# Three attention projections joined with their score cores, with early loads of the first stacks

### Which function is being tuned?

```python
x = x + attn0(norm(x))            # causal; q, k, v = silu(x @ W.T); q and k rescaled per head
x = x + xattn0(norm(x), ctx)      # q from x, k and v from ctx, with bq, bk, bv; padding mask
x = x + moe(norm(x))              # top-1 gated experts
x = x + ret(norm(x))              # running mean of sigmoids, two layer norms, FFN
x = x + xattn1(norm(x), ctx)      # as xattn0, no mask
x = x + bitlinear(norm(x))

def attention(q, k, v, scale):    # per batch and head
    scores = q @ k.T * scale      # 512 x 512
    p = softmax(masked(scores))
    return (p @ v) @ Wo + bo
```

### Which lines change?

A projection and its core are now in one block. The stacks of batch 0 (`qs0`, `ks0`) and the first mask for q have memory of their own, beside that of the projection, and `load_first` loads them from the queue of SP ahead of the stores of the last two batches. Everything that reuses memory of the projection (the stacks of batch 1, values, probabilities) waits for the projection's last stores (`stored`); TensorE waits for the last evictions of the PSUM banks (`plain`, `late`). Semaphores get fixed ranges, and their clearing moves into the projections. The bias columns are read contiguously as `bqk` and brought into the order of the features by a product with a 0/1 matrix `swap`; the DRAM copy is gone. For core 1, GpSimd's start has another order: the ones of the k mask and the `zero` tile come after the first `parts`.

```diff
-def phase_project(k, tag, w, ctx_dram=None):
+def phase_project(k, tag, w, block, load_first, ctx_dram=None):
...
-                    sp.wait_ge(k.columns_kept, 16 * len(k.columns))
-                    for j, (s, m) in enumerate(QK4):
-                        src = k.columns[tag][s].rearrange("(h e) -> e h", e=HD)[m * (HD // 2):(m + 1) * (HD // 2), :]
-                        sp.dma_start(small[:, j:j + 1], src, allow_slow_non_contiguous=True).then_inc(s_w, 16)
+                sp.dma_start(bqk[:, :], w["bqk"]).then_inc(s_w, 16)
                 sp.dma_start(bv[:, :], over_partitions(w["bv"])).then_inc(s_w, 16)
             sp.wait_ge(s_ones, 2)
-                for it, par, b in batches(sp):
+            for it, par, b, _, left in unrolled(sp):
+                if left == 1:
+                    sp.wait_ge(s_st[0], 80)
+                    load_first(sp)
...
+                pe.wait_ge(s_swap, 5)
+                for to in range(KC):
+                    for m in range(KC):
+                        last = nc.tensor.matmul(ps[5][:, 2 * to:2 * to + 2], swap[:, m, to, :],
+                                                bqk[:, :].rearrange("p (s m) -> p m s", m=KC)[:, m, :], start=(m == 0), stop=(m == KC - 1))
+                last.then_inc(s_swap, 1)
...
+                act.wait_ge(s_swap, 6)
+                nc.scalar.activation(small[:, :].rearrange("p (s m) -> p m s", m=KC), ps[5][:, 0:4].rearrange("p (m s) -> p m s", s=2),
+                                     ACT.Copy).then_inc(s_swap, 1)
...
+                if p == 0 and not own:
+                    dve.wait_ge(s_swap, 1)
+                    for m in range(KC):
+                        for to in range(KC):
+                            nc.vector.tensor_copy(swap[:, m, to, :].rearrange("p (e h) -> p e h", h=H)[:, :, 8 * m:8 * m + 8],
+                                                  k.ident[:, :].rearrange("p (h e) -> p e h", e=HD)[:, 8 * to:8 * to + 8, :]).then_inc(s_swap, 1)
...
-def phase_core(k, tag, scale, follow, causal=False, mask=None, clear=False):
+def phase_core(k, tag, scale, project, follow, causal=False, mask=None, clear=False):
...
+        def load_first(eng):
+            if mask is not None:
+                eng.dma_start(raw_q0[:, :, :], mask[0][0].rearrange("(i p) t -> p i t", p=P)).then_inc(s_raw0, 16)
+            for half in range(2):
+                for r, n in REPS:
+                    src = k.split[0, 0, 0:n, :, half * 8:half * 8 + 8, :].rearrange("c e h t -> (c e) (h t)")
+                    eng.dma_start(qs0[r * HD:(r + n) * HD, half * 8:half * 8 + 8, :].rearrange("e h t -> e (h t)"), src).then_inc(s_ld0, 16)
+                for r, n in REPS:
+                    src = k.split[0, 1, 3 - n:3, :, half * 8:half * 8 + 8, :].rearrange("c e h t -> (c e) (h t)")
+                    eng.dma_start(ks0[r * HD:(r + n) * HD, half * 8:half * 8 + 8, :].rearrange("e h t -> e (h t)"), src).then_inc(s_ld0, 16)
+
+        with nc.Block() as block:
+            before_core = project(block, load_first)
...
             @block.sync
             def _(sp):
-                load_q(sp, 0, 0, 0, 4, s_ld0[0])
+                for done in before_core["stored"]:
+                    sp.wait_ge(*done)
+                sp.wait_ge(k.cleared, CLEARED[tag])
                 if mask is not None:
-                    load_mask(0, 0)
-                load_q(sp, 0, 0, 4, 8, s_ld0[1])
+                    sp.dma_start(raw_k[0][:, :, :], mask[1][0].rearrange("(i p) t -> p i t", p=P)).then_inc(s_raw0, 16)
                 load_values(0, 0)
-                for q in range(2, QUADS):
-                    load_q(sp, 0, 0, 4 * q, 4 * q + 4, s_ld0[q])
...
                 def start():
+                    pe.wait_ge(k.cleared, CLEARED[tag])
                     pe.wait_ge(s_const, CONSTS)
+                    pe.wait_ge(s_ld0, 2 * 16 * LOADS)
+                    for done in before_core["plain"]:
+                        pe.wait_ge(*done)
                     for u in range(AHEAD):
-                        if u % QUNITS == 0:
-                            pe.wait_ge(s_ld0[u // QUNITS], 16 * LOADS)
                         scores(u, 0, 0, True)
...
                 start()
+                for done in before_core["late"]:
+                    pe.wait_ge(*done)
```

More of the change, by code:

```diff
@@ L42 @@
 ALLX = (0, 1)
-SEM_BASE, SEM_BANK = 99, 68
+SEM_BASE, SEMS = 99, 141
+PROJ_SEMS = (0, 45)
+SEM_AT = dict(start=(140, 1), proj0=(0, 55), core0=(55, 45), out0=(100, 40), proj1=(0, 45), core1=(45, 50), route=(95, 46), moe=(0, 45),
+              ret=(89, 52), proj2=(0, 45), core2=(45, 44), bit=(89, 52))
 class Phase:
@@ L55, in __init__ @@
         self.ctx, self.sems = ExitStack(), {}
[L56 to L59, removed]
+        self.low, self.most = SEM_AT[tag]
     def __enter__(self):
@@ L78, in sem @@
         if name not in self.sems:
[L79 to L80 removed]
+            assert len(self.sems) < self.most, self.tag
+            self.sems[name] = self.ctx.enter_context(self.nc.semaphore(f"{self.tag}_{name}", num=SEM_BASE + self.low + len(self.sems)))
         return self.sems[name]
@@ new lines, in phase_project, with _ @@
+        w_all = 16 * 5
+        @block.sync
+        def _(sp):
+            for dst, src in ((wq, w["q"]), (wk, w["k"]), (wv, w["v"])):
+                sp.dma_start(dst[:, :, :], rows(src)).then_inc(s_w, 16)
+            if own:
+                sp.wait_ge(s_same, 1)
+                for s in range(2):
+                    sp.dma_start(small[32 * s:32 * s + H, 0:1], w["factors"].rearrange("(h e) (s g) -> s e g h", e=HD, s=2)[s, 0],
+                                 allow_slow_non_contiguous=True).then_inc(s_w, 16)
+            else:
+                sp.dma_start(bqk[:, :], w["bqk"]).then_inc(s_w, 16)
+                sp.dma_start(bv[:, :], over_partitions(w["bv"])).then_inc(s_w, 16)
+            sp.wait_ge(s_ones, 2)
+            for it, par, b, _, left in unrolled(sp):
+                if left == 1:
+                    sp.wait_ge(s_st[0], 80)
+                    load_first(sp)
+                sp.wait_ge(s_vev[par], it * 4 + 4)
+                sp.dma_start(k.values[ds(b, 1)].rearrange("b (i p) f -> p (b i) f", p=P),
+                             vst[par][:, :, :, :].rearrange("p i h w -> p i (h w)")).then_inc(s_st[par], 16)
+                for j, (s, m) in enumerate(QK4):
+                    for made in (s_hi, s_mid, s_lo):
+                        sp.wait_ge(made[par], it * 4 + j + 1)
+                    sp.dma_start(k.split[ds(b, 1), s, :, m * (HD // 2):(m + 1) * (HD // 2), :, :].rearrange("b c e h t -> (e h) (b c) t"),
+                                 parts[par][:, s, m, :, :]).then_inc(s_st[par], 16)
+            for par in ALLX:
+                sp.wait_ge(s_st[par], B // 2 * 80)
@@ new lines, in _, with low @@
+        @block.gpsimd
+        def _(pool):
+            if tag == "proj1":
+                clear_sems(pool, 45, SEMS)
+                pool.sem_inc(k.cleared, 1)
+            if tag == "proj2":
+                clear_sems(pool, 89, SEMS)
+                pool.sem_inc(k.cleared, 1)
+            if own:
+                nc.gpsimd.memset(small[:, :], 0.0).then_inc(s_same, 1)
+                nc.gpsimd.memset(head_of[:, :], 0.0).then_inc(s_same, 1)
+            else:
+                nc.gpsimd.memset(swap[:, :, :, :], 0.0).then_inc(s_swap, 1)
+            for p in ALLX:
+                norm.power(pool, p, 0)
+            for p in ALLX:
+                nc.gpsimd.memset(vst[p][:, :, :, :], 0.0).then_inc(s_zero, 1)
+            def low(it, par):
+                for j, (s, m) in enumerate(QK4):
+                    pool.wait_ge(s_rest[par], it * 4 + j + 1)
+                    pool.wait_ge(s_mid[par], it * 4 + j + 1)
+                    nc.gpsimd.tensor_tensor(parts[par][:, s, m, part_at(s, 2), :], rest[j][:, :], parts[par][:, s, m, part_at(s, 1), :],
+                                            ALU.subtract).then_inc(s_lo[par], 1)
+            for it, par, b, first, left in pipelined(pool):
+                if left == 2:
+                    norm.power(pool, par, it + 1)
+                if own:
+                    if not first:
+                        pool.wait_ge(*before(s_n2, it, par, 1))
+                    for j in range(4):
+                        pool.wait_ge(s_ev[par], it * 4 + j + 1)
+                        nc.gpsimd.tensor_tensor(square[j][:, :], qk[par][j][:, :], qk[par][j][:, :], ALU.mult).then_inc(s_sq[par], 1)
+                if not first:
+                    low(*prior(it, par))
+            low(B // 2 - 1, 1)
@@ new lines, in _, with copies_x, copies_ctx, load_ctx @@
+        @block.scalar
+        def _(act):
+            def copies_x(it, par):
+                act.wait_ge(s_xT[par], it + 1)
+                act.wait_ge(s_vm[par], it * 2)
+                for c in range(KC):
+                    nc.scalar.activation(xnT[par][:, c, :], ps[c][:, :], ACT.Copy).then_inc(s_xnT[par], 1)
+            def copies_ctx(it, par):
```

(126 more changed lines are left out.)

733 lines of the change are left out of this document (305 added, 428 removed).

### What does the profiler show before the change?

The page is one execution under the profiler, slowest core; times in us unless marked ns, Lnnn a source line. Parts: engine busy times, 40 slices in busy tenths (PEclk is TensorE's granted clock), DMA queues, the critical chain, the costliest instruction groups (busy, mean ns, idle before and its releaser), DMA issues. The chain is left out here.

```text
span 2727.3 us, 44615 instructions
## 1 busy us (share of the span) xinstructions
PE 2288.6 (84%) x12404; PEld 1204.1 (44%) x12453; DVE 1523.8 (56%) x4210; ACT 1245.9 (46%) x1912; POOL 737.8 (27%) x898
## 2 busy tenths in 40 slices
PE   7968989968679999999719999389996969999965
PEld 3423434445423333334609999256664512222233
DVE  6756667715467776774500000346644568878857
ACT  4635555515526665665103333123323737767720
POOL 4541212213443232221140000354442522212220
PEclk9968999989879999999859999699998969999987
DMA  3456565434764554433645454210003775646331
GB/s 127 154 157 138 127 158 124 118 102 154 250 143 95 132 123 112 116 99 111 216 160 190 173 186 161 75 36 0 0 0 101 249 168 111 149 101 138 106 103 50
DMA packets 222554, 341.87 MB, mean 125 GB/s; under 512 B 44460, under 2 KB 144300, under 8 KB 214188
## 3 DMA queue, kind: packets, MB, share of 16 engines
q1 hardware_dynamic: 187604, 267.89, 36.3%
q10 hardware_dynamic: 31704, 63.58, 7.4%
q0 software_dynamic: 3072, 8.39, 1.0%
HBM read 226.03 MB, written 111.81 MB: 124 GB/s over the span
## 5 line engine op out<-in xcount | busy, mean ns | idle before, releaser
L1102 ACT ACTIVATE core_probs<-core_t 128x1024 f32<-128x1024 f32 (+3 forms) x768 | 684.9, 915 | 434.5 <-PE core_t L1024 188.5
L982 PE MATMUL core_s<-core_ks,core_qs 96*128 96x512 bf16 (+3 forms) x1536 | 513.7, 374 | 114.5 <-DMA core_ks<-qk_split 61.5
L1021 PE MATMUL core_t<-core_qs,core_ks 99*128 99x512 bf16 (+3 forms) x1536 | 484.8, 361 | 32.6 <-DMA core_qs<-core_maxrow 28.5
L1166 DVE CUSTOM_DVE_ANT_0 core_scratch<-core_s,core_add_q 128x512 f32<-128x512 f32 x512 | 341.8, 690 | 159.8 <-PE core_s L982 134.2
L982 PEld LDWEIGHTS core_s<-core_ks,core_qs 96*128 96x128 bf16 x1536 | 147.0, 99 | 545.2 <-DVE core_rowmax L1166 241.6
L1008 PE MATMUL core_o<-core_probs,core_vs 128*32 128x512 f32 (+3 forms) x3072 | 371.2, 555 | 1.0 <-ACT core_probs L1102 0.9
L1169 DVE TENSOR_REDUCE core_rowmax<-core_s 128x1 f32<-128x512 f32 x512 | 325.5, 683 | 70.3 <-PE core_s L982 62.7
L1166 DVE CUSTOM_DVE_ANT_0 core_scratch<-core_s,core_ahead_q 128x128 f32<-128x128 f32 (+3 forms) x512 | 236.8, 487 | 116.2 <-PE core_s L982 100.8
L893 POOL CAST core_maxpart<-core_rowmax 128x16 bf16<-128x16 f32 x96 | 18.8, 196 | 871.2 <-issue 384.8
L1021 PEld LDWEIGHTS core_t<-core_qs,core_ks 99*128 99x128 bf16 x1536 | 147.8, 99 | 159.9 <-issue 36.9
L1744 DVE TENSOR_TENSOR moe_y<-moe_bank,moe_b 128x256 f32<-128x256 f32 x39 | 16.6, 425 | 323.2 <-PE moe_bank L1685 323.2
(11 more groups left out here) (223 smaller groups left out, 3184.2 us busy)
## 6 DMA issues: line engine op xcount, KB each, us to landing
moe_w1t<-in_moe_w ACTq DMA_DIRECT2D x39, 1024.0 KB, 4.9
qk_split<-proj_parts SPq DMA_DIRECT2D x96, 384.0 KB, 2.7
v_heads<-proj_v SPq DMA_DIRECT2D x24, 1024.0 KB, 5.1
core_vs<-v_heads SPq DMA_DIRECT2D x24, 1024.0 KB, 10.7
core_over<-attn_recips SPq DMA_DIRECT2D x96, 256.0 KB
attn_turned<-core_turned SPq DMA_DIRECT2D x96, 256.0 KB, 8.3
core_qs<-qk_split SPq DMA_DIRECT2D x42, 384.0 KB, 5.3
core_ks<-qk_split SPq DMA_DIRECT2D x42, 384.0 KB, 8.0
```

Of the source, the lines that this page charges most:

```text
L982: nc.tensor.matmul(s_bank[slot_of(u) % RING_BANKS][:, 0:n], qs[par][0:SROWS, h, i * P:(i + 1) * P], ks[par][0:SROWS, h, 0:n], start=True, ...
L1021: last = nc.tensor.matmul(out, ks[par][0:MROWS, h, kt * P:(kt + 1) * P], qs[par][0:MROWS, h, c0:N], start=True, stop=not masked)
L1102: nc.scalar.activation(probs[s % 2][:, 2 * pair:2 * pair + 2, c0:N], t_bank[pair][:, :, c0:N], ACT.Exp, scale=scale).then_inc(s_exp[pair], 1)
L1166: nc.vector.tensor_tensor_reduce(out=scratch[slot_of(u) % RING_BANKS][:, 0:n], in0=bank[:, 0:n], in1=add, scale=1.0, scalar=-3.0e38, op0=A ...
```

### How long did it take before?

| | |
|---|---|
| time, median of 3 | 2735.41 us (2729.0 to 2736.53) |
| the profiled execution | 2729.0 us, span 2727.3 us |
| PE busy | 2288.6 us, 84% |
| DVE / ACT / POOL busy | 56% / 46% / 27% |
| granted TensorE clock, mean | 0.91 |

### What happened to the run time?

The edit saved 1.6% of the run time.

| | before | after |
|---|---|---|
| time, median | 2734.01 us (2729.0 to 2736.53) | 2689.74 us (2684.33 to 2690.67) |
| ratio, 95% interval | | 0.9836 (0.9816 to 0.9856) |
| span of the profiled execution | 2727.3 us | 2687.2 us |

The change makes the kernel about 44 us faster; the prediction was 2697 us. In the profile it is 40.1 us; the profiled execution of the kernel before is the shortest of its four. The table cuts the span at the last TensorE instruction of each stage, as the timeline gives it, so that the differences add up.

The account below looks back on a forecast made before the run. TensorE is busy 84% of the span; at the seams between projection and core only waiting bounds the time. 2735.4 less 39 (core starts) less 2 (biases) plus 3 (delayed stores) gives about 2697 us, range 2682 to 2714.

Parts of the forecast that it names:

- The starts of the cores: Seams between projection and core: early loads leave the path, GpSimd ends last; scores or maxima 8.5, 19 and 11.5 us sooner.
- Nearly all of it reaches the end: Engines after each core's start follow it in lockstep, so nearly all of the 39 us reaches the kernel's end.
- the delayed stores and values: Projection's last two batches: 3 MB of loads delay stores, values and batch 1 stacks; 3 us taken back.
- The bias columns: Second and third projection starts: one contiguous load for four scattered saves perhaps 1 us each after extra work, 2 us.
- The strongest way to the other side: Projection seams: early loads stall stores, waits only move, about 2738 us; chances: within 0.3% 0.04, slower 0.02.

### Why was the prediction right, and where three of its steps missed?

**Main cause.** The kernel became faster (2734.0 to 2689.7 us) because the first stacks of each core, and the first mask of the second core, are loaded while the projection before it still runs. With the stacks loaded after the projection's stores, in the old arrangement and all else as changed, the kernel took 2720.2 us, so the early stacks are worth about 30 us. With only the mask loaded after the stores it took 2707.9 us, 18 us more. The two overlap in the second core, which needs both, so they don't add up. The new way of the bias columns gives about 7 us more, as told below. Merging the blocks brings little by itself: with early mask and new bias path, but late stacks, the kernel is only 12 us faster than before. GpSimd's new order in the second core was not priced apart.

**The starts of the cores (forecast: 8.5, 19 and 11.5 us sooner).** The prediction took the loads off the path and let GpSimd end last, with its last low parts, its constants and, in the second core, the mask addition. That held in the first core, and for the first maxima of the second, where the addition ended 1.6 us after the first scores began. The first scores of the first core came 9.1 us sooner (17.1 to 8.0 us after the projection's last product), the first maxima of the second 19.6 us sooner (36.2 to 16.6).

In the third core this step failed: the first scores came only 7.4 us sooner, since the last stack landed at 2163.2, 4 us after GpSimd's first constant (2159.1). The prediction gave the early loads no time of their own. The twelve loads, 3 MB, took 20.8 us from the first issue to the last landing, were issued only from 6.4 us before the projection's last product on, and TensorE waits for all of them. The DMA engines were busy 99% of the time between that product and the first scores. The stores among them were the smaller part of it: the 384 packets of the stacks, of 8 KB each, took 83% of the engines' time over the 20.8 us, and with the stacks loaded after all stores had landed the twelve took 20.5 us. The loads of the first eight heads had landed at 2154.6, so by this trace a wait for halves would have left GpSimd last here too; no run tried that with early loads. The third core still ended 10.7 us sooner, because its first row maxima landed 8.4 us after their issue instead of 11.7 us.

**"Nearly all of it reaches the end" (forecast: 39 us less 3).** This step failed in part: the three cores ended 31.4 us sooner in the profile. Most of the missing part is in the second core, where 21.5 us of lead at the first transposed score had become 12.5 us at the first values product. The give-back was not the delayed stores and values, which the prediction had deducted, but GpSimd's order: 6.9 us of filling rows, 5.4 us of mask addition and 1.9 us of mask ones for batch 1 stood ahead of the second part of the maxima. While the start was late, the same wait had cost little (no wait for the parts over 0.8 us in the kernel before). With the 7.3 us of mask work moved behind that part, TensorE's wait for it fell from 6.05 to 0.96 us and the second core ended 7.3 us sooner (535.5 to 528.2); the kernel took 2677.0 us. In the first core a lead of 9.1 us ended as 5.8, but the same code took 375.8 to 385.1 us there in the profiles of five kernels that load its stacks early, so that difference isn't resolved.

**The bias columns (forecast: 2 us saved at the starts of two projections).** Wrong in place and, at the place named, in sign. In those two projections the time went up, by 2.8 and 1.0 us: the wait for the biases fell by only 1.3 us in both together (32.5 to 31.2), while TensorE's work from the first to the last product of the third projection went from 98.4 to 100.1 us. Beside a kernel with the scattered loads and without the product, the contiguous load and the product cost 2.8 and 0.7 us. Some 2 us of the 2.8 lie in the granted clock at the start of the second projection: over its first 11.8 us it was 0.63 in the changed kernel and 0.82 in the kernel with the mask loaded late, where the code is the same and the stage took 109.9 instead of 111.9 us. What the prediction left out is where the old way had its cost: two copies of together 1,024 four-byte elements, issued just as the first output stage waits for the last softmax sums. Without them that stage was 43.2 us long instead of 54.9. With the copies put back and unused, it took 52.1 us again; with the whole old way it took 53.6 us and the kernel 2697.1. Two places of the Trainium skill bear on this: "DMA: Bandwidth & Descriptors", Specifications, puts the smallest transfer at line rate at 512 bytes, and its section "Issuing engines are not separate DMA queues" says that DMAs of all issuing engines run on the same 16 engines. The trace agrees with the second: 1,032 packets from ScalarE's queue held up DMAs that SP had issued, and one that needs 5 us took 14 to 18 us. Of the first it shows that these packets moved 0.00 MB and took 7.7% of the engines' time.

**The sum.** 2697 us was forecast and 2689.7 us measured, inside the range from 2682 to 2714. That it is so near is in part luck. In the profile, where the gain is 40.1 us, two misses offset each other: the cores gave 31.4 us where 36 were forecast after the deduction, and the bias columns 7.9 us (11.7 in the output stage less 3.8 at the two projections) where 2 were forecast. The other stages make up the remaining 0.8 us. The medians differ by 44.3 us, 4 more than the profiles; no stage can be named for these.

**The strongest way to the other side** (stores stall, the waits only move, 2738 us) didn't come about. Half of it is in the trace: in the third core four stores take 13.5 us to issue behind the loads, and the values are asked for 27.7 us after the projection's last product instead of 16.9. But the values are needed only after the row maxima have landed, so this had room.

### What carries over to other kernels?

At a seam between two stages list what each engine does from its last work of the one to its first work of the other, and load the next stage's first inputs ahead of the last stores, as far as dependences and memory allow. Count the time that these loads take themselves, here 20.8 us for 3 MB, and what part of them the first work really needs. Then look at the order on the engine that becomes the limit, here GpSimd, since work that was hidden behind a late start comes onto the path. Load every first input early, not only the largest: a mask that came late cost 18 us with the stacks already there, part of it because the early stacks had put back the stores it waited for. Price a scattered DMA by its packets and by what else needs the DMA engines at that moment, not by its bytes or by the engine that issues it.

### What did the runs show of the hardware?

- 1,032 packets that moved 4 KB in all delayed unrelated DMAs, although they came from another queue: the 256 KB `core_over` DMA took 14 and 18 us from its issue to the work that it released, and 5 us without them.
- Issuing isn't free when loads are queued: after twelve stack loads of 3 MB together, four store issues of SP took 13.5 us, and 4.2 us where the stacks are loaded after the stores.
- Twelve stack loads of 3 MB together took 20.8 us from the first issue to the last landing among the last stores of a projection, and 20.5 us after all stores had landed. Over 14.6 us of the first case the DMA engines were busy 99% and moved 191 GB/s.
- The start of a stage can change with the granted clock alone. The second projection begins after 10 us with TensorE idle. The windows view of its first 12 us, in the changed kernel:

```profile
610.40:622.00 11.60, 11.28 (x41) 8.25 (x42) 5.08 (x20) 5.85 (x11) 1.60 (x2) 0.62 0.13 45
```

and in the kernel whose GpSimd does the mask work for batch 1 later, with the same code here:

```profile
605.60:617.40 11.80, 11.30 (x53) 8.27 (x54) 4.88 (x20) 7.85 (x16) 1.40 (x2) 0.88 0.14 44
```

The granted clock is 0.62 in one and 0.88 in the other, so the lower of the two levels, 1.2 and 2.4 GHz, held for more of the stretch in the first; the stage took 111.9 and 109.5 us. In the six kernels with the permutation product it took TensorE 99.6 to 102.4 us from the first to the last product of this projection. A difference of one or two microseconds at such a start isn't resolved by one profile, and the price of the permutation product is no better known than that.
